# Attention stages of the expert loop at other slots, more weight tiles split on VectorE, query squares scaled on ScalarE, x_lo read from PSUM

## The chip, the core and the metric

The kernel runs on one core of one Trainium2 chip. The metric is the device time in microseconds of one execution. The profiled execution is one more, with a span that the hardware profiler took.

## The reference

16 rows of 128 tokens are looked up in a table (token embedding, 128 wide). Then comes one layer: attention by squared distance, and a soft tree of eight experts. Both take a layer norm without weights of h and add to h.

```python
h = take(tok_w, x)                                  # 16 x 128 x 128
Q, K, V = n(h) @ Wq.T, n(h) @ Wk.T, n(h) @ Wv.T     # heads of 64, V of 128
dist = maximum(q_sq[:, :, None] + k_sq[:, None, :] - 2 * Q @ K.T, 0)
h = h + softmax(-dist / (2 * lam * lam)) @ V        # lam = max(exp(log_lambda), 0.001)
p = sigmoid(n(h) @ rw.T + rb)                       # 7 nodes -> 8 leaf probabilities
y[e] = gelu(n(h) @ w1[e] + b1[e]) @ w2[e] + b2[e]   # 128 -> 512 -> 128, eight experts
h = h + sum_e leaf[e] * y[e]
```

## The kernel before

**Tiling.** The 16 rows of tokens are taken as four groups of four, 512 tokens each. A group's expert part is 16 units: unit u is half of expert u // 2, that is 256 of its 512 hidden columns. Every product of the experts is made in fp32r from high and low parts: x_hi, x_lo, w_hi, w_lo, g_hi, g_lo, three matmuls of 512 columns each (hi by hi, hi by lo, lo by hi). `up(g, u)` on TensorE writes the hidden values of a unit to a bank pair `hid` in six matmuls; ScalarE's `gelu` makes g_full, and the high part g_hi as a copy; VectorE's `split` makes g_lo by a subtraction, and g_hi as well for units 1, 6, 9, 10 and 15; `down(g, u)` on TensorE is six matmuls into bank `y`. After two units VectorE's `mix` multiplies an expert's output by its leaf values leaf_bc, and GpSimd's `add` sums into acc. After the last add, `sum_turn` turns acc and VectorE's `finish` adds it to h.

**Order.** Each engine runs its own queue in the order in which the code is written; there is no scheduler. Each has a loop over groups g and slots s of 0 to 15. In slot s TensorE runs up(g, s+2) and down(g, s); the other engines run gelu and split of unit s+2. In slots 14 and 15 the unit is unit 0 or 1 of the next group n = g+1. Between these, for g of 0 to 2, stand the attention stages of group n, hung on slots by lines such as `if s == 8: probs_turned(c)`, where c is the next group's chunk. An instruction that waits for a semaphore holds all behind it on its engine.

**Stages of the next group.** GpSimd gathers four rows of h from the table (`gather`). VectorE's `moments(0, c)` makes the norm's statistics, GpSimd's `inverse_deviation` the power -1/2, VectorE's `normalize` the rows xn. TensorE's `norm_turn` turns them and ScalarE's `turned` copies them to xn_t. `keys_queries`, `values_queries`, `scores` (TensorE), `keys`, `query_squares`, `values` (ScalarE), `queries`, `query_norms`, `shifts` (VectorE) lead to the exponentials of `softmax` (ScalarE), which has another function table than gelu: a table load stands ahead of it and another behind it. `probs_turn` (TensorE), `probs_turned` (VectorE, prob_t) and `attend` (both) end the attention. `moments(1, c)` and the same chain again give the expert input: `input_high` (x_hi) and `expert_input` (x_t) on ScalarE, `input_low` (x_lo) on VectorE. `router` (TensorE), `router_bias` (VectorE, z), `router_tanh` (ScalarE, th), `leaves` (VectorE, four small operations), `leaf_turn` (TensorE) and `leaves_turned` (ScalarE, leaf_t) make the leaf values, which the DMA queue of SyncE writes to memory and reads back spread over all partitions (leaf_bc).

**Weights.** 16 tiles of 128 by 512 (w1 and w2 of each expert) come in by DMA in the opening. ScalarE makes each w_hi (`weights_high`), GpSimd w_lo of 14 of them (`weights_low`), VectorE of two; these run on through group 0. up and down of group 0 wait for them.

**Opening.** Group 0 goes through the attention in two halves of two rows (`first`, `second`), before the loop. Matmuls on the identity (`fill`) keep TensorE busy in the gaps.

Banks pa[0] and pa[1] of PSUM serve all stages of the next group.

## Time and profile before

| what | value |
|---|---|
| median of 3 runs | 247.2 us (246.39 to 248.79) |
| profiled execution, its own time | 248.63 us |
| its span | 246.8 us |
| TensorE matmul busy | 221.9 us, 90% of the span |
| VectorE busy | 183.4 us, 74% |
| ScalarE busy | 174.1 us, 71% |
| GpSimd busy | 92.6 us, 38% |
| mean granted clock of TensorE | 0.986 |

The span is the profiled execution from its first instruction to its last; its own time has some 1.8 us around it. PE is TensorE's matmuls, PEld its weight loads, DVE is VectorE, ACT ScalarE, POOL GpSimd, SP SyncE. L644 is line 644 of the kernel before. "Idle before" is how long the engine had nothing running ahead of an instruction, and the releaser is whom it waited for.

### The profile page before, as it was taken

The page shows a single profiled execution, that of the slowest core. Times are in us where ns is not written, and L with a number is a line of the kernel's source. Part 1 is how long each engine was busy: PE and PEld are TensorE (multiplying, and loading weights), DVE is VectorE, ACT ScalarE, POOL GpSimd, SP SyncE. Part 2 cuts the span into 40 slices and gives each one's busy share as a digit, 9 for nine tenths or more (in the row PEclk, how much of TensorE's full clock was granted, in tenths as well). Part 3 has the DMA queues.
Part 4 walks back from the last instruction along what each step waited for, and adds up shares of the span by engine and source line. Part 5 has one row for each costly group of instructions (what it writes and reads, how often), then busy time and mean ns, then how long its engine had stood idle before and what let it go on. Part 6 is the DMA issues. An engine that isn't in the chain of part 4 may idle for free.

```text
span 246.8 us, 3065 instructions
## 1 busy us (share of the span) xinstructions
PE 221.9 (90%) x1032; PEld 177.8 (72%) x1032; DVE 183.4 (74%) x331; ACT 174.1 (71%) x262; POOL 92.6 (38%) x74
## 2 busy tenths in 40 slices
PE   1986898999987799899999899999999899999993
PEld 0764776788865688688886677788887678888881
DVE  2668576899896779577696779668696776868684
ACT  2276599889866188777977398777977488786850
POOL 4664612768615954022205934022215410222222
PEclk9999799999999799999999999999999999999999
DMA  2599008000000018200000019100000029000001
GB/s 59 142 314 279 3 3 336 5 3 0 0 0 0 13 35 310 72 1 4 1 0 0 24 35 328 43 3 0 0 1 0 3 50 336 0 0 3 0 0 43
DMA packets 11261, 15.11 MB, mean 61 GB/s; under 512 B 1311, under 2 KB 7918, under 8 KB 11246
## 3 DMA queue, kind: packets, MB, share of 16 engines
q1 hardware_dynamic: 10558, 13.87, 17.1%
q0 software_dynamic: 512, 1.05, 1.7%
q8 instruction: 8, 0.13, 0.2%
q14 instruction: 7, 0.06, 0.1%
q10 hardware_dynamic: 176, 0.01, 0.0%
HBM read 13.81 MB, written 1.11 MB: 60 GB/s over the span
## 4 chain that ended last, share of the span: by engine, by line
PE 55%; DVE 21%; ACT 11%; POOL 6%; issue 4%; SPq 1%; DMA 1%; ACTq 0%; DVEq 0%
PE hid L849 9%; PE hid L845 8%; PE hid L846 8%; PE y L872 8%; PE y L873 7%; PE y L877 7%; DVE g_lo L644 6%; ACT g_full L458 5%; DVE xn L558 3%; POOL acc L353 3%; POOL rstd_attn L340 2%; DVE h L600 2%; PE pa L783 2%; DVE g_hi L642 2%; PE pa L797 2%
## 5 line engine op out<-in xcount | busy, mean ns | idle before, releaser
L644 DVE TENSOR_TENSOR g_lo<-g_full,g_hi 128x1024 fp32r<-128x1024 f32 x64 | 87.8, 1373 | 27.0 <-ACT g_hi L466 26.3
L458 ACT ACTIVATE g_full<-hid,small_t 128x512 f32<-128x512 f32 x128 | 85.2, 687 | 24.1 <-PE hid L849 18.0
L353 POOL TENSOR_TENSOR acc<-acc,part 128x512 f32<-128x512 f32 x27 | 41.3, 1530 | 119.5 <-DVE part L654 119.5
L845 PE MATMUL hid<-x_hi,w_hi 128*128 128x512 f32 (+1 forms) x132 | 53.8, 408 | 0.8 <-ACT x_hi L442 0.8
L849 PE MATMUL hid<-x_lo,w_hi 128*128 128x512 f32 (+1 forms) x132 | 52.2, 396 | 2.6 <-DVE x_lo L611 2.6
L872 PE MATMUL y<-g_hi,w_hi 128*128 128x512 f32 x128 | 52.1, 407 | 1.6 <-issue 1.6
L846 PE MATMUL hid<-x_hi,w_lo 128*128 128x512 f32 (+1 forms) x132 | 51.4, 389 | 0.0
L873 PE MATMUL y<-g_hi,w_lo 128*128 128x512 f32 x128 | 51.1, 400 | 0.0
L466 ACT ACTIVATE g_hi<-g_full 128x1024 fp32r<-128x1024 f32 x44 | 46.7, 1060 | 1.4
L877 PE MATMUL y<-g_lo,w_hi 128*128 128x512 f32 x128 | 40.9, 401 | 0.9 <-DVE g_lo L644 0.9
L849 PEld LDWEIGHTS hid<-x_lo,w_hi 128*128 128x128 f32 x132 | 25.3, 192 | 9.0 <-DVE x_lo L611 3.8
L845 PEld LDWEIGHTS hid<-x_hi,w_hi 128*128 128x128 f32 x132 | 25.4, 193 | 6.3 <-ACT x_hi L442 0.9
L877 PEld LDWEIGHTS y<-g_lo,w_hi 128*128 128x128 f32 x128 | 24.1, 190 | 7.7 <-DVE g_lo L644 2.1
L872 PEld LDWEIGHTS y<-g_hi,w_hi 128*128 128x128 f32 x128 | 24.3, 190 | 6.9 <-issue 1.7
L846 PEld LDWEIGHTS hid<-x_hi,w_lo 128*128 128x128 f32 x132 | 25.5, 193 | 4.6
L873 PEld LDWEIGHTS y<-g_hi,w_lo 128*128 128x128 f32 x128 | 24.4, 191 | 5.5
L346 POOL TENSOR_TENSOR w_lo<-w_raw,w_hi 128x512 fp32r<-128x512 f32 x14 | 23.1, 1665 | 12.0 <-DVE xn L558 10.5
L642 DVE CAST g_hi<-g_full 128x1024 fp32r<-128x1024 f32 x20 | 16.7, 837 | 7.3 <-ACT g_full L458 7.0
L654 DVE SCALAR_TENSOR_TENSOR part<-y,small_t,leaf_bc 128x512 f32<-128x512 f32 x27 | 20.1, 745 | 0.1
L333 POOL DMA_INDIRECT h<-in_L_tok_w_dram,ids_cols x16 | 16.9, 1056 | 6.0 <-issue 3.3
L404 ACT ACTIVATE w_hi<-w_raw 128x512 fp32r<-128x512 f32 x16 | 9.6, 624 | 3.4 <-DMA w_raw<-in_L_ffn_w_dram 3.4
L783 PE MATMUL pa<-ident,xn 128*128 128x128 f32 x28 | 4.9, 294 | 7.4 <-DVE xn L558 7.4
(118 smaller groups left out, 190.0 us busy)
## 6 DMA issues: line engine op xcount, KB each, us to landing
leaf_bc<-leaf_scratch SPq DMA_DIRECT2D x16, 512.0 KB, 5.5
w_raw<-in_L_ffn_w_dram SPq DMA_DIRECT2D x16, 256.0 KB, 5.9
out_dram<-h SPq DMA_DIRECT2D x3, 256.0 KB, 2.2
h<-in_L_tok_w_dram,ids_cols POOLq DMA_INDIRECT x16, 2.6
out_dram<-h SPq DMA_DIRECT2D x2, 128.0 KB, 1.9
wv_rows<-in_L_attn_Wv_dram SPq DMA_DIRECT2D x1, 64.0 KB
leaf_scratch<-leaf_t SPq DMA_DIRECT2D x4, 16.0 KB, 1.4
wkq_rows<-in_L_attn_Wk_dram SPq DMA_DIRECT2D x1, 32.0 KB
```

The costliest lines, as they stand in the source:

```text
L346: nc.gpsimd.tensor_tensor(lo_tile(t), raw_tile(t), hi_tile(t).bitcast(f32), ALU.subtract).then_inc(w_lo_pool, 1)
L353: nc.gpsimd.tensor_tensor(acc[:, :], acc[:, :], part[:, e % 2, :], ALU.add).then_inc(added, 1)
L458: last = nc.scalar.activation(g_full[:, u % 2, t * N:(t + 1) * N], hid[u % 2][:, t * N:(t + 1) * N], ACT.Gelu, bias=b1_t(e, kp * UT + t))
L466: nc.scalar.activation(g_hi[:, u % HS, :], g_full[:, u % 2, :], ACT.Copy).then_inc(g_hi_act, 1)
L642: dve.tensor_copy(g_hi[:, u % HS, :], g_full[:, u % 2, :]).then_inc(g_hi_dve, 1)
L644: dve.tensor_tensor(g_lo[:, u % HS, :], g_full[:, u % 2, :], g_hi[:, u % HS, :].bitcast(f32), ALU.subtract).then_inc(g_lo_done, 1)
L845: mm(dst, w_hi, x_hi[:, toks], start=True, stop=False)
L846: mm(dst, w_lo, x_hi[:, toks], start=False, stop=False)
L849: return mm(dst, w_hi, x_lo[:, toks], start=False, stop=True)
L872: mm(dst, w2_hi[:, e, k, :], g_hi[:, u % HS, t * N:(t + 1) * N], start=k == 0, stop=False)
L873: mm(dst, w2_lo[:, e, k, :], g_hi[:, u % HS, t * N:(t + 1) * N], start=False, stop=False)
L877: last = mm(dst, w2_hi[:, e, k, :], g_lo[:, u % HS, t * N:(t + 1) * N], start=False, stop=k == KT - 1)
```

## The change

The stages of the next group stand at other slots, and in another order inside a slot, on all four engines. The ones that matter most:

- ScalarE runs softmax behind gelu(8) (slot 6) and no longer behind gelu(9) (slot 7); input_high in slot 13 behind gelu(15), and expert_input, which now waits for x_lo in every group, in slot 14; router_tanh in slot 15 and leaves_turned in slot 0 of the next group.
- TensorE runs norm_turn(0) and scores and probs_turn ahead of down of their slot and no longer behind it; router in slot 14 behind up(n, 0), and leaf_turn in slot 0 of the next group. keys_queries of groups 2 and 3 waits for finish of the group before the last.
- VectorE runs input_low in slot 13 ahead of split(15), from the PSUM bank; router_bias in slot 15; moments(0) of the group after next in slot 15 (it was slot 0), normalize(0) in slot 1 (slot 0 for g = 0) ahead of the split; leaves in slot 0 of the next group, finish in slot 2. query_norms is one reduction, since ScalarE squares the queries with a scale of sqrt(1 / (2 lam^2)).
- GpSimd issues the gathers in slots 12, 13 (two) and 14. Its w_lo run closer together, and three of the opening wait until a normalize is done.
- VectorE makes w_hi of tiles 12 to 15, in slots 2 and 7 of group 0; ScalarE makes the others, more of them ahead of the loop.
- In the opening TensorE runs the eight matmuls on x_hi of the first half, and then its four on x_lo.

```diff
@@ GpSimd: opening and loop
-            weights_low((2,))
+            weights_low((2, 3))
...
             inverse_deviation(1, first)
-            weights_low((3,))
+            pool.wait_ge(ln_done[1], first.turn)
+            weights_low((4,))
             inverse_deviation(1, second)
-            pool.wait_ge(ln_done[1], len(HALVES))
-            weights_low((4, 5))
...
-            later_tiles = {2: (6,), 3: (7, 8), 4: (9,), 5: (10,), 6: (11,), 7: (12,), 8: (13,), 9: (14,), 12: (15,)}
+            pool.wait_ge(ln_done[1], second.turn)
+            weights_low((5,))
+            inverse_deviation(0, whole(1))
+            pool.wait_ge(ln_done[0], whole(1).turn)
...
+            later_tiles = {0: (6,), 1: (7,), 2: (8,), 3: (9,), 4: (10,), 5: (11,), 6: (12,), 7: (13,), 8: (14,), 9: (15,)}
+            gathers = {12: (0,), 13: (1, 2), 14: (3,)}
...
                 for s in range(U):
-                    if n < G and s == 0:
-                        inverse_deviation(0, whole(n))
...
-                        pool.wait_ge(ln_done[0], last_turn(n))
+                    if n < G and s == 11:
+                        inverse_deviation(1, whole(n))
+                    if n + 1 < G and s == 15:
+                        inverse_deviation(0, whole(n + 1))
                     if s % 2 == 0 and s > 2:
                         add(g, s // 2 - 1)
-                    if n < G and s == 10:
-                        inverse_deviation(1, whole(n))
                     if g == 0 and s in later_tiles:
                         weights_low(later_tiles[s])
-                    if n + 1 < G and s >= 12:
-                        gather((n + 1) * GB + s - 12, gathered_group[n])
+                    if n + 1 < G and s in gathers:
+                        for b in gathers[s]:
+                            gather((n + 1) * GB + b, gathered_group[n])
@@ ScalarE: loop
-                    if c and s == 3:
-                        turned(c)
-                    if c and s == 13:
+                    if c and s == 14:
                         expert_input(c)
-                        input_high(c)
-                    if c and s == 14:
-                        router_tanh(n)
...
                         gelu(n, s + 2 - U)
-                    if c and s == 3:
-                        keys(c)
-                        query_squares(*c.pairs[0])
-                        values(*c.pairs[0])
-                    if c and s == 4:
-                        query_squares(*c.pairs[1])
-                        values(*c.pairs[1])
-                    if c and s == 7:
-                        softmax(c)
-                    if c and s == 15:
-                        leaves_turned(n)
+                    if s == 0 and g > 0:
+                        leaves_turned(g)
+                    if c:
+                        if s == 2:
+                            turned(c)
+                        if s == 3:
+                            keys(c)
+                            query_squares(*c.pairs[0])
+                            values(*c.pairs[0])
+                        if s == 4:
+                            query_squares(*c.pairs[1])
+                            values(*c.pairs[1])
+                        if s == 6:
+                            softmax(c)
+                        if s == 13:
+                            input_high(c)
+                        if s == 15:
+                            router_tanh(n)
@@ VectorE: loop
+                    if s == 0 and g > 0:
+                        leaves(g)
+                        mix(g - 1, E - 1)
+                    if s == 2 and g > 0:
+                        finish(g - 1)
+                    if g == 0 and s == 2:
+                        weights_high((12, 13))
+                    if g == 0 and s == 7:
+                        weights_high((14, 15))
                     if s == 3:
                         mix(g, 0)
-                    if s % 2 == 0 and s > 2:
+                    if s % 2 == 0 and s > 2 and s != 10:
                         mix(g, s // 2 - 1)
-                    if s == 0 and g > 0:
-                        mix(g - 1, E - 1)
                     if c:
+                        if s == 1 and g > 0:
+                            normalize(0, c)
                         if s == 4:
                             queries(c)
-                            query_norms(*c.pairs[0])
                         if s == 5:
-                            query_norms(*c.pairs[1])
-                        if s == 6:
+                            query_norms(c)
...
                         if s == 11:
                             normalize(1, c)
-                        if s == 14:
+                        if s == 13:
                             input_low(c)
+                        if s == 15:
                             router_bias(n)
-                            leaves(n)
+                    if n + 1 < G and s == 15:
+                        moments(0, whole(n + 1))
...
                         split(n, s + 2 - U)
-                    if s == 1 and g > 0:
-                        finish(g - 1)
-                    if c and s == 0 and g > 0:
-                        moments(0, c)
-                    if c and s == 1:
+                    if s == 9:
+                        mix(g, 4)
+                    if g == 0 and s == 0:
                         normalize(0, c)
@@ TensorE: opening and loop
-                    up_tile(u, t, tokens(first), first.turn if u == 0 and t == 0 else 0)
+                    up_high(u, t, tokens(first))
+            pe.wait_ge(x_lo_ready, first.turn)
+            for u in range(2):
+                for t in range(UT):
+                    up_low(u, t, tokens(first))
...
                     if c:
+                        if s == 2:
+                            norm_turn(0, c)
...
                             values_queries(*c.pairs[0])
+                        if s == 5:
+                            scores(c)
+                        if s == 8:
+                            probs_turn(c)
...
                     if s != U - 2:
                         down(g, s)
-                    if g == 0 and s == 0:
-                        leaf_turn(0)
+                    if s == 0:
+                        leaf_turn(g)
...
                     if c:
-                        if s == 2:
-                            norm_turn(0, c)
                         if s == 4:
                             values_queries(*c.pairs[1])
-                        if s == 5:
-                            scores(c)
-                        if s == 8:
-                            probs_turn(c)
                         if s == 12:
                             norm_turn(1, c)
-                        if s == 13:
+                        if s == 14:
                             router(n)
-                        if s == 15:
-                            leaf_turn(n)
```

The first place is VectorE's queue at the border of groups 1 and 2. Names: part is mix(6) of the old group, g_lo and the cast g_hi are units 0 and 1, z, side and leaf the router's small operations, stats_attn and moment_attn the moments of group 3. Before:

```order
L654 SCALAR_TENSOR_TENSOR part<-y,small_t,leaf_bc 128x512 [waits added,leaf_spread3,down_done]
L611 TENSOR_TENSOR x_lo<-x_t,x_hi 128x512 [waits x_t_ready,x_hi_ready]
L617 TENSOR_TENSOR z<-pa,rb_bc 128x28 [waits router_done]
L626 TENSOR_SCALAR side<-th 128x28 [waits th_ready]
L627 TENSOR_SCALAR side<-th 128x28
L629 TENSOR_TENSOR leaf<-side 128x16 [waits side_ready]
L632 TENSOR_TENSOR leaf<-leaf,side 128x4x8 [waits leaf2_ready]
L644 TENSOR_TENSOR g_lo<-g_full,g_hi 128x1024 [waits g_hi_act]
L642 CAST g_hi<-g_full 128x1024 [waits down_done,gelu_done]
L644 TENSOR_TENSOR g_lo<-g_full,g_hi 128x1024 [waits g_hi_dve]
```

The same place now, from the mix of expert 6 on:

```order
L664 SCALAR_TENSOR_TENSOR part<-y,small_t,leaf_bc 128x512 [waits added,leaf_spread3,down_done]
L654 TENSOR_TENSOR g_lo<-g_full,g_hi 128x1024 [waits g_hi_act]
L627 TENSOR_TENSOR z<-pa,rb_bc 128x28 [waits router_done]
L562 BN_STATS stats_attn<-h 128x6 [waits gathered_group3]
L562 BN_STATS stats_attn<-h 128x6 x3
L566 BN_AGGR moment_attn<-stats_attn 128x2 [waits ln_stats_attn]
L566 BN_AGGR moment_attn<-stats_attn 128x2 x3
L569 TENSOR_SCALAR veps_attn<-moment_attn 128x4 [waits ln_moments_attn]
L652 CAST g_hi<-g_full 128x1024 [waits down_done,gelu_done]
L654 TENSOR_TENSOR g_lo<-g_full,g_hi 128x1024 [waits g_hi_dve]
L636 TENSOR_SCALAR side<-th 128x28 [waits th_ready]
```

x_lo has moved to in front of this piece, the moments of group 3 with their wait for the gathers stand ahead of unit 1, and the leaves behind it.

The second is ScalarE's queue in group 1 from gelu(8) on, g_full being the two halves of a gelu, and prob the softmax. Before:

```order
L458 ACTIVATE g_full<-hid,small_t 128x512 [waits g_lo_done,up_done]
L458 ACTIVATE g_full<-hid,small_t 128x512 [waits up_done]
L466 ACTIVATE g_hi<-g_full 128x1024 [waits down_done,gelu_done]
L458 ACTIVATE g_full<-hid,small_t 128x512 [waits g_lo_done,up_done]
L458 ACTIVATE g_full<-hid,small_t 128x512 [waits up_done]
L428 ACT_TABLE_LOAD
L428 ACTIVATE prob<-pa,shift,lam 128x128 [waits shift_ready]
L428 ACTIVATE prob<-pa,shift,lam 128x128 x3
L458 ACT_TABLE_LOAD [waits g_lo_done]
L458 ACTIVATE g_full<-hid,small_t 128x512 [waits up_done] x2
```

Now:

```order
L473 ACTIVATE g_full<-hid,small_t 128x512 [waits g_lo_done,up_done]
L473 ACTIVATE g_full<-hid,small_t 128x512 [waits up_done]
L480 ACTIVATE g_hi<-g_full 128x1024 [waits down_done,gelu_done]
L444 ACT_TABLE_LOAD
L444 ACTIVATE prob<-pa,shift,lam 128x128 [waits shift_ready]
L444 ACTIVATE prob<-pa,shift,lam 128x128 x3
L473 ACT_TABLE_LOAD [waits g_lo_done]
L473 ACTIVATE g_full<-hid,small_t 128x512 [waits up_done] x2
```

The softmax with its two table loads has moved ahead of a gelu, that of unit 9. VectorE's rows for g_hi(9), g_lo(9), mix(3) and prob_t stand in the same order in both.

The third is GpSimd's queue at the end of group 1: acc are the adds, h the gathers. Before:

```order
L353 TENSOR_TENSOR acc<-acc,part 128x512 [waits added,mixed]
L333 DMA h<-in_L_tok_w_dram,ids_cols 128x128 x2
L353 TENSOR_TENSOR acc<-acc,part 128x512 [waits added,mixed]
L333 DMA h<-in_L_tok_w_dram,ids_cols 128x128 x2
L353 TENSOR_TENSOR acc<-acc,part 128x512 [waits added,mixed]
L340 TENSOR_TENSOR rstd_attn<-veps_attn,neg_half 128x4 [waits ln_var_attn]
```

Now:

```order
L364 TENSOR_TENSOR acc<-acc,part 128x512 [waits added,mixed]
L341 DMA h<-in_L_tok_w_dram,ids_cols 128x128 x3
L364 TENSOR_TENSOR acc<-acc,part 128x512 [waits added,mixed]
L341 DMA h<-in_L_tok_w_dram,ids_cols 128x128
L348 TENSOR_TENSOR rstd_attn<-veps_attn,neg_half 128x4 [waits ln_var_attn]
```

The add of expert 6 is now ahead of the last gather alone.

## Rows read from the trace of the kernel before

**Rows 1.** Stretches: engine busy times (instructions), granted clock, DMA share, GB/s

```profile
92.50:147.00 54.50, 51.87 (x245) 41.76 (x244) 41.20 (x77) 41.25 (x61) 18.20 (x13) 1.00 0.15 49
```

**Rows 2.** The chain of waits in the last group: start, length, what

```profile
207.94 0.46 PE y L877 x2
...
210.73 0.47 PE y L877 x2
```

**Rows 3.** TensorE's timeline: start, length, what, idle before and its releaser

```profile
41.33 0.66 PE L783 MATMUL pa<-ident,xn 128*128 128x128 f32 x4 [1.21 <-DVE xn L558]
...
72.19 0.73 PE L877 MATMUL y<-g_lo,w_hi 128*128 128x512 f32 x2 [0.90 <-DVE g_lo L644]
...
77.28 0.65 PE L783 MATMUL pa<-ident,xn 128*128 128x128 f32 x4 [1.56 <-DVE xn L558]
...
83.13 0.76 PE L872 MATMUL y<-g_hi,w_hi 128*128 128x512 f32 x1 [1.63 <-issue]
...
100.31 0.66 PE L783 MATMUL pa<-ident,xn 128*128 128x128 f32 x4 [1.02 <-DVE xn L558]
...
133.75 0.66 PE L783 MATMUL pa<-ident,xn 128*128 128x128 f32 x4 [0.59 <-DVE xn L558]
...
140.95 0.50 PE L849 MATMUL hid<-x_lo,w_hi 128*128 128x512 f32 x1 [1.01 <-DVE x_lo L611]
```

**Rows 4.** The stretch behind the wait before 83.13, columns as in rows 1

```profile
83.10:86.20 3.10, 3.07 (x7) 2.48 (x8) 2.81 (x5) 0.23 (x1) 2.71 (x2) 0.50 0.12 26
```

**Rows 5.** GpSimd's timeline, group 0, slot 12

```profile
81.25 1.78 POOL L346 TENSOR_TENSOR w_lo<-w_raw,w_hi 128x512 fp32r<-128x512 f32 x1
```

**Rows 6.** Timelines of ScalarE, VectorE and TensorE in the opening

```profile
21.31 1.13 ACT L404 ACTIVATE w_hi<-w_raw 128x512 fp32r<-128x512 f32 x2
...
21.61 1.56 DVE L558 TENSOR_SCALAR xn<-h,moment_ffn,rstd_ffn 128x128 f32<-128x128 f32 x2 [0.51 <-POOL rstd_ffn L340]
...
25.28 0.58 PE L849 MATMUL hid<-x_lo,w_hi 128*128 128x256 f32 x1 [0.58 <-DVE x_lo L611]
```

**Rows 7.** TensorE's timeline, group 1: first matmul after up(8)

```profile
113.57 0.40 PE L872 MATMUL y<-g_hi,w_hi 128*128 128x512 f32 x1
```

**Rows 8.** ScalarE's timeline around the softmax of group 1

```profile
114.49 1.06 ACT L466 ACTIVATE g_hi<-g_full 128x1024 fp32r<-128x1024 f32 x1
...
117.28 1.28 ACT L428 ACT_TABLE_LOAD   x1
...
121.39 2.43 ACT L458 ACTIVATE g_full<-hid,small_t 128x512 f32<-128x512 f32 x4
```

**Rows 9.** VectorE's timeline, group 0's g_hi(10), then slots 7 and 8 of group 1

```profile
64.25 1.68 DVE L642 CAST g_hi<-g_full 128x1024 fp32r<-128x1024 f32 x1 [0.89 <-ACT g_full L458]
...
117.29 0.69 DVE L642 CAST g_hi<-g_full 128x1024 fp32r<-128x1024 f32 x1 [0.48 <-ACT g_full L458]
...
118.02 1.22 DVE L644 TENSOR_TENSOR g_lo<-g_full,g_hi 128x1024 fp32r<-128x1024 f32 x1
...
119.16 0.74 DVE L654 SCALAR_TENSOR_TENSOR part<-y,small_t,leaf_bc 128x512 f32<-128x512 f32 x1
...
121.18 0.69 DVE L587 TENSOR_SCALAR prob_t<-pa 128x512 f32<-128x512 f32 x1 [1.28 <-PE pa L814]
```

**Rows 10.** TensorE's timeline, group 1: first matmul after up(15)

```profile
135.63 0.39 PE L872 MATMUL y<-g_hi,w_hi 128*128 128x512 f32 x1
```

**Rows 11.** GpSimd's timeline at the end of group 1: an add, the fourth gather

```profile
135.57 2.19 POOL L353 TENSOR_TENSOR acc<-acc,part 128x512 f32<-128x512 f32 x1 [3.03 <-DVE part L654]
...
143.46 0.94 POOL L333 DMA_INDIRECT h<-in_L_tok_w_dram,ids_cols  x1 [0.30 <-issue]
```

**Rows 12.** The page's DMA issues: last column is us from issue to landing

```profile
h<-in_L_tok_w_dram,ids_cols POOLq DMA_INDIRECT x16, 2.6
```

**Rows 13.** VectorE's timeline: moments of the attention norm, group 2

```profile
150.16 0.86 DVE L545 BATCH_NORM_STATS2 stats_attn<-h 128x6 f32<-128x128 f32 x4
...
151.46 0.17 DVE L552 TENSOR_SCALAR veps_attn<-moment_attn 128x4 f32<-128x4 f32 x1
```

94 lines of the change are left out of this document (55 added, 39 removed).

## Prediction

> **What bounds the kernel now.** I read the stretches first: TensorE is busy 51.87 of 54.50 us in the group from 92.5 us [rows 1]. So TensorE's queue sets the time. The chain of waits gives its bare pace: the last two matmuls of a unit's down part start at 207.94 and 210.73, 2.79 us apart [rows 2]. A unit is six matmuls up and six down, so each half costs 1.40 us, one matmul 0.233. An edit is then worth only what it adds to or takes from TensorE's idle time. TensorE's timeline lists those [rows 3], and they are all that there are after 31 us, but for 1.04, 0.53 and 0.99 us at 154.86, 188.33 and 195.53, the same three waits one group later than 100.31, 133.75 and 140.95. Together 10.5 us, and one of them has a sequel. The "issue" wait of 1.63 us before 83.13 ends when GpSimd's w_lo of the last weight tile, started at 81.25 and 1.78 us long [rows 5], ends at 83.03. That is its releaser. Behind it the granted clock is 0.50 (the lower of the two levels, 1.2 GHz) for 3.10 us [rows 4]; half of that, 1.55 us, is lost. The other idle times of 0.6 to 1.56 us after 31 us have the full clock behind them.
>
> **What goes.** Four terms.
> (a) The last w_lo comes at slot 9 instead of 12 and its high part is cast earlier, in VectorE. Its consumer comes at slot 14. Gone: 1.63 + 1.55 = 3.2 us. The four casts that VectorE takes over fall in slots 2 and 7 of group 0, where the two table loads of ScalarE's softmax leave it idle; the dropped floor products pay for the rest. I put them at nothing; without that cover they cost at most four times half of a g_hi of 1024 columns (0.69), 1.4 us.
> (b) x_lo is made in front of split(15) and waits for x_hi alone. Count from R, the end of up(15), which is 135.63 before [rows 10]. Gelu of unit 15 ends at R+0.9, x_hi at R+1.5, x_lo at R+2.2; TensorE asks for it after down(13), down(14) and two matmuls, at R+3.3. The waits of 1.01 and 0.99 us go: 2.0 us. Next behind it is x_hi, asked for at R+2.8, 1.3 us spare.
> (c) The attention norm's rows are ready earlier, by a unit in group 0 and by about a slot in groups 1 and 2, since moments and normalize have moved up. norm_turn itself comes 1.4 us earlier on TensorE. Of 1.21, 1.02 and 1.04 us [rows 3] I leave 0.3 in group 0 (keys_queries now waits for xn_t behind gelu(4)): 3.0 us.
> (d) In the opening, xn took 1.56 us for two pieces because a w_lo ran on GpSimd beside it [rows 6]; GpSimd now waits until xn is made. In ScalarE a third w_hi (0.57 us) fills the way to x_hi, which still comes some 0.65 us earlier. TensorE runs eight high matmuls before it asks for x_lo, so the 0.58 us before 25.28 goes [rows 6], and the second half's turn follows sooner. Between 0.6 and 2.2 us, taken as 1.8.
>
> **What comes: the softmax before gelu(9).** Let T be the end of up(8), 113.57 before [rows 7]; the scores move inside TensorE's queue without changing T. ScalarE: gelu(8) ends at T+0.9, its g_hi at T+2.0 (114.49 + 1.06) [rows 8]. Now softmax follows at once: table load, four exponentials and a table load again take from 117.28 to 121.39, 4.1 us [rows 8], so gelu(9) ends at T+7.35, its own 1.25 us included. VectorE's order stays g_hi(9), g_lo(9), mix(3), prob_t, and before it ran the first three while ScalarE did the softmax: from 117.29 to 119.9, with 1.28 us idle in front of prob_t [rows 9]. Now they start after the softmax: T+7.4, then 0.73, 1.14, 0.75 and 0.69 us [rows 9], prob_t at T+10.7. TensorE gets to attend after down(6), up(9), down(7), up(10), the turn of the probabilities (0.42), down(8) and up(11), at T+8.9. It waits 1.8 us. The lag runs on to the second norm: VectorE is 1.55 us late there, while TensorE, held back 1.8, has its old wait of 0.59 cut to 0.3. In group 0 g_hi(10) started at 64.25 [rows 9] after 0.89 us of idling, measured from T half a microsecond later than in group 1, and TensorE had 0.90 us at 72.19 to take a lag up with: 1.05 there. (e) = 1.05 + 1.55 + 1.55 = 4.15 us more.
>
> **What comes: the leaves behind the gathers.** VectorE's order at the border of groups 0 and 1, and of 1 and 2, is now z, moments of the group after next, g_hi(1), g_lo(1), leaves; and TensorE asks for the leaves right behind down(n,0). TensorE from R: down 13 and 14, up 0, router 0.8, up 1, down 15, up 2, down 0, so the leaf turn is due at R+10.6. VectorE has z at R+7.5 and then waits for four gathers. GpSimd issues three, then add(6), then the fourth. Before, the fourth was issued at 143.46, R+7.8 [rows 11], and add(6) stood between the second and third; now g_lo(n,0) of VectorE falls on that add, and an add beside a g_lo took 2.19 us [rows 11] where one alone takes 1.3. So it is issued at R+7.7 to R+8.7. A gather takes 2.6 us to land [rows 12]: moments start at R+10.3 to R+11.2, take 1.45 us [rows 13], then 0.73 + 1.14 us for unit 1 [rows 9] and four small dependent operations of 0.17 us with their gaps [rows 13], 0.7 us. Leaves are there at R+14.3 to R+15.3, and up to R+16 if the inverse deviation on GpSimd holds the first small one. TensorE waits 3.7 to 5.4 us; I take 4.3, near the low end, which the traced issue time supports. If no operation of GpSimd were stretched it would still be 2.2. Behind this wait stand up(n,3) and everything after it. Twice: (f) = 8.6 us. Group 3 has no moments and no gathers in front: leaves at R+10.1, nothing.
> The leaf values reach leaf_bc some 7 us after the turn; mix(n,0) in slot 3 comes 9 us after it, so this stays hidden.
>
> **The clock behind it.** No row shows an idle time of 4 us among dense matmuls. The nearest are 1.63 us, with half clock behind it [rows 4], and 1.56 us, without. This one is over twice the first, so I count the drop: (g) = 2 × 1.55 = 3.1 us, bounds 0 and 3.1. The Trainium skill, "TensorE: Matmul & The Clock Gate", Part 1, says that the throttled state is the default and activity releases it; by that rule the drop comes at both waits, and the three at attend may or may not have it. For the gather, the Trainium skill, "DMA: Bandwidth & Descriptors", "Anatomy of one DMA — SWDGE (gpsimd) path", has a fit of 2.0 us plus bytes over 436 thousand: an estimate of 2.15 us for 64 KB, against the 2.6 of the row, so by the page each leaf wait would be 0.45 shorter and the result 0.9 less. The row decides.
>
> **Sum.** -3.2 - 2.0 - 3.0 - 1.8 + 4.15 + 8.6 + 3.1 = +5.85 us. On the profiled span of 246.8 that gives 252.7, with 1.8 around it 254.5 against 248.6 for that execution. The median of the runs is 247.2, which the same difference takes to 253.0.
>
> **Rivals.**
> 1. The gathers have landed when VectorE gets there. The point is R+7.5: if the fourth is issued before R+4.9, the leaf wait is 0.9 to 1.5 us and the clock stays. -10.0 + 4.15 + 2.4 = -3.4: 243.8, faster. Against it stands the issue time of [rows 11] and that add(6) waits for mix(6), which is behind x_lo and split(15). 15%.
> 2. The waits come at their lower end, 2.2 each, with no drop: -5.85 + 4.4 = -1.4, 245.8. 12%.
> 3. The wait is 4.3 but the clock holds: +2.75, 250.0. 18%.
> 4. The clock falls after attend as well, or GpSimd's work holds VectorE longer: +1.55 for each of three, up to 257.7. 13%.
> 5. VectorE gets round prob_t and the leaves some way that I don't see; all that goes, goes: 237. 5%.
> Forecast, 37%: its own range is 250.5 to 255. The range of 8 in 10 takes in rivals 2 to 4 and the edge of 1: 244 to 258. Faster by over 1% (what a measurement of this kernel tells from no change): 0.19; within 1%: 0.18; slower: 0.63.
>
> **What the profile after would show.** A wait of TensorE before each attend, released by prob_t, near 1.8 us, three times; a wait of about 4 us before the second and third leaf turn, released by the last leaf product, with VectorE idle before the moments and a DMA as its releaser; half clock behind; no idle before the first x_lo matmul of groups 2 and 3, none at the first norm's turn of groups 1 and 2, and no 1.63 us at slot 14 of group 0. The prediction is wrong if VectorE's moments at the border start without a wait, or if prob_t starts before gelu(9) is split.

## The result, and the profile after

The changed kernel takes 254.62 us (median of 4 runs, 253.86 to 255.16) against 248.00 for the kernel before beside it (246.39 to 251.38): ratio 1.029, 95% interval 1.022 to 1.036. It is slower. (The ratios leave out executions over 1.5% above the fastest of the same kernel, which show a lower clock; here that is one of the kernel before, 251.38 us.) Its profiled execution took 254.6 us with a span of 252.8, which is 6.0 more than before.

TensorE's timeline of the changed kernel, rows with an idle time (start, duration, then in brackets the idle time and its releaser), answers to [rows 3]:

```profile
62.27 1.16 PE L845 MATMUL pa<-v,prob_t 128*128 128x129 f32 x8 [1.60 <-DVE prob_t L602]
74.85 0.66 PE L805 MATMUL pa<-ident,xn 128*128 128x128 f32 x4 [1.56 <-DVE xn L575]
91.71 0.29 PE L856 MATMUL pa<-ident,leaf 128*32 128x128 f32 x1 [4.19 <-DVE leaf L642]
123.29 1.16 PE L845 MATMUL pa<-v,prob_t 128*128 128x129 f32 x8 [1.59 <-DVE prob_t L602]
134.89 0.66 PE L805 MATMUL pa<-ident,xn 128*128 128x128 f32 x4 [0.67 <-DVE xn L575]
151.72 0.39 PE L856 MATMUL pa<-ident,leaf 128*32 128x128 f32 x1 [4.15 <-DVE leaf L642]
184.00 1.16 PE L845 MATMUL pa<-v,prob_t 128*128 128x129 f32 x8 [1.59 <-DVE prob_t L602]
```

Five rows are new: three attend stages that wait 1.6 us for prob_t, and two leaf turns that wait 4.2 us for the last leaf product. What was to go is gone: no wait at the first norm's turn (41.33, 100.31 and 154.86 before), none for x_lo (140.95, 195.53), none at slot 14 (83.13). After 31 us only 0.21 us at 44.43, 0.69 at 195.61 and 1.30 at 249.17 are left beside these rows. The last is TensorE's wait ahead of the final transposes. It is 1.30 before as well, at 243.16, where the prediction's list left it out; it changes no difference.

The stretches behind the two leaf turns (length, busy time of the five engines, then the granted clock) answer to [rows 4]:

```profile
92.00:94.00 2.00, 2.00 (x6) 1.52 (x6) 2.00 (x3) 0.94 (x2) 1.63 (x1) 0.50 0.03 8
94.00:96.00 2.00, 2.00 (x8) 1.58 (x7) 1.41 (x4) 1.38 (x3) 0.56 (x1) 0.68 0.52 176
...
153.00:155.00 2.00, 2.00 (x6) 1.52 (x6) 2.00 (x4) 0.98 (x2) 1.57 (x1) 0.50 0.10 33
155.00:157.00 2.00, 2.00 (x8) 1.52 (x6) 0.91 (x3) 1.46 (x2) 0.00 (x0) 0.57 0.86 274
157.00:159.00 2.00, 2.00 (x14) 1.69 (x13) 1.34 (x2) 0.77 (x2) 0.00 (x0) 1.00 1.06 414
```

The clock is at its lower level until about 95.3 and 156.6 us. VectorE's timeline shows both causes. First the softmax ahead of gelu(9) in group 1, answering to [rows 9]; then the border to group 2, answering to [rows 13]:

```profile
120.02 0.69 DVE L652 CAST g_hi<-g_full 128x1024 fp32r<-128x1024 f32 x1 [4.17 <-ACT g_full L473]
120.75 1.23 DVE L654 TENSOR_TENSOR g_lo<-g_full,g_hi 128x1024 fp32r<-128x1024 f32 x1
121.89 0.74 DVE L664 SCALAR_TENSOR_TENSOR part<-y,small_t,leaf_bc 128x512 f32<-128x512 f32 x1
122.55 0.68 DVE L602 TENSOR_SCALAR prob_t<-pa 128x512 f32<-128x512 f32 x1
...
142.95 2.35 DVE L654 TENSOR_TENSOR g_lo<-g_full,g_hi 128x1024 fp32r<-128x1024 f32 x1 [1.56 <-ACT g_hi L480]
145.22 0.17 DVE L627 TENSOR_TENSOR z<-pa,rb_bc 128x28 f32<-128x28 f32 x1
147.68 0.87 DVE L562 BATCH_NORM_STATS2 stats_attn<-h 128x6 f32<-128x128 f32 x4 [2.29 <-DMA h<-in_L_tok_w_dram,ids_cols]
...
149.08 0.69 DVE L652 CAST g_hi<-g_full 128x1024 fp32r<-128x1024 f32 x1
149.81 1.23 DVE L654 TENSOR_TENSOR g_lo<-g_full,g_hi 128x1024 fp32r<-128x1024 f32 x1
...
151.45 0.21 DVE L642 TENSOR_TENSOR leaf<-leaf,side 128x32 f32<-128x32 f32 x1
```

VectorE idles 4.17 us while ScalarE does the softmax, and only then starts the row that ends in prob_t. At the border it idles 2.29 us for the gathers. The releaser is the fourth gather, in GpSimd's timeline of group 1, beside the add ahead of it ([rows 11]):

```profile
136.71 2.20 POOL L364 TENSOR_TENSOR acc<-acc,part 128x512 f32<-128x512 f32 x1 [3.03 <-DVE part L664]
...
142.90 1.30 POOL L364 TENSOR_TENSOR acc<-acc,part 128x512 f32<-128x512 f32 x1
144.37 1.77 POOL L341 DMA_INDIRECT h<-in_L_tok_w_dram,ids_cols  x1 [0.16 <-issue]
```

The span's difference can be read between events that stand at the same place in both: the up of the opening's second half, and the second norm's turn of each group.

| stretch, until | before | after | change | of what |
|---|---|---|---|---|
| second half's up | 28.68 | 26.05 | -2.63 | the opening |
| second norm, group 0 | 77.28 | 74.85 | +0.20 | -1.21 norm, -0.90 lag, +1.60 attend, +0.21; 0.50 in no idle row |
| second norm, group 1 | 133.75 | 134.89 | +3.57 | -1.63 w_lo and -1.55 clock, -1.02 norm, +4.19 leaves and +1.5 clock, +1.59 attend, +0.08; 0.4 in no row |
| second norm, group 2 | 188.33 | 195.61 | +6.14 | -1.01 x_lo, -1.04 norm, +4.15 leaves and +2.2 clock, +1.59 attend, +0.16; 0.1 in no row |
| end of the span | 246.8 | 252.8 | -1.28 | -0.99 x_lo; 0.3 in no row |

The changes add up to +6.0. The 0.50 of group 0 lies at two waits that the timeline lists with no idle time, since the listed lengths of matmuls in a row overlap. The first norm's turn starts at 36.14 us, just behind VectorE's xn (34.97 + 1.11) and 0.45 behind the matmul ahead of it; the keys' matmuls start at 39.67, just behind ScalarE's xn_t (39.04 + 0.58) and 0.49 behind the one ahead. The pace of such a step elsewhere is 0.23. The two clock figures come from the early-gathers kernel below: from the leaf turn to the second norm, idle times taken off, it needs 39.4 us in groups 1 and 2 at the full clock, the changed kernel 40.9 and 41.6.

### The profile page after: what moved, and what is told of

It is laid out like the page before. It is cut to its first block, busy times and chain, and to the rows that moved or that the text cites. A ratio compares the mean times of both kernels' runs of the same rounds, so it can differ in the third digit from the quotient of the medians.

```text
span 252.8 us, 3056 instructions
## 1 busy us (share of the span) xinstructions
PE 223.1 (88%) x1032; PEld 177.8 (70%) x1032; DVE 182.5 (72%) x324; ACT 171.8 (68%) x258; POOL 94.6 (37%) x74
## 3 DMA queue, kind: packets, MB, share of 16 engines
q0 software_dynamic: 512, 1.05, 1.6%
HBM read 13.81 MB, written 1.11 MB: 59 GB/s over the span
## 4 chain that ended last, share of the span: by engine, by line
PE 43%; DVE 24%; ACT 11%; POOL 11%; issue 5%; DMA 5%; DVEq 0%; ACTq 0%; POOLq 0%
DVE g_lo L654 7%; PE y L903 6%; PE hid L872 6%; PE hid L877 6%; PE y L904 6%; PE hid L873 6%; PE y L908 6%; POOL acc L364 5%; DMA h<-in_L_tok_w_dram,ids_cols 4%; ACT g_full L473 4%; DVE g_hi L652 3%; POOL h L341 3%; DVE part L664 2%; DVE xn L575 2%; POOL rstd_ffn L348 2%
## 5 line engine op out<-in xcount | busy, mean ns | idle before, releaser
L364 POOL TENSOR_TENSOR acc<-acc,part 128x512 f32<-128x512 f32 x27 | 42.5, 1575 | 128.0 <-DVE part L664 127.9
L903 PE MATMUL y<-g_hi,w_hi 128*128 128x512 f32 x128 | 52.9, 413 | 0.2 <-DVE acc L664 0.2
L652 DVE CAST g_hi<-g_full 128x1024 fp32r<-128x1024 f32 x20 | 17.4, 871 | 10.4 <-ACT g_full L473 10.1
L341 POOL DMA_INDIRECT h<-in_L_tok_w_dram,ids_cols x16 | 18.4, 1150 | 5.9 <-issue 3.4
L575 DVE TENSOR_SCALAR xn<-h,moment_ffn,rstd_ffn 128x128 f32<-128x128 f32 x16 | 4.6, 343 | 7.5 <-POOL rstd_ffn L348 7.5
L419 ACT ACTIVATE w_hi<-w_raw 128x512 fp32r<-128x512 f32 x12 | 7.1, 622 | 3.2 <-DMA w_raw<-in_L_ffn_w_dram 3.2
```

Of the source, the lines that this page charges most:

```text
L341: nc.gpsimd.indirect_dma_start(out=h[:, b, :], out_offset=None, in_=tok_w, in_offset=bass.IndirectOffsetOnAxis(ap=ids_cols[:, b:b + 1], ax ...
L364: nc.gpsimd.tensor_tensor(acc[:, :], acc[:, :], part[:, e % 2, :], ALU.add).then_inc(added, 1)
L903: mm(dst, w2_hi[:, e, k, :], g_hi[:, u % HS, t * N:(t + 1) * N], start=k == 0, stop=False)
```

## The experiments

Twelve kernels ran; ratios are to the kernel before, timed on the same chip. Spans are of the profiled executions, to be held against 246.8 before and 252.8 changed.

**Moments back behind the leaves.** VectorE's moments and GpSimd's inverse deviation of groups 2 and 3 go back to slot 0.

```
-                    if n + 1 < G and s == 15:
-                        moments(0, whole(n + 1))
...
                         mix(g - 1, E - 1)
+                        if c:
+                            moments(0, c)
...
-                    if n + 1 < G and s == 15:
-                        inverse_deviation(0, whole(n + 1))
+                    if n < G and g > 0 and s == 0:
+                        inverse_deviation(0, whole(n))
```

> The changed kernel with one move undone: the moments of the attention norm of the group after next stand behind the leaves and the last mix again, and the inverse deviation behind them on GpSimd. If the leaves came late because they stood behind moments that wait for gathers, the two waits of TensorE before the leaf turn (4.19 and 4.15 us) fall to 0 to 0.3, the half clock behind them goes too (some 4.1 us), and the norm's turn may get a wait of up to 0.5 us back in two groups: span 240 to 241.5 us against 252.8. If the leaves are late for a cause of their own (router, tanh and leaf turn in later slots), a wait of over 1 us stays at each leaf turn and the span is over 245.

Measured: 244.61 us, ratio 0.985 (0.980 to 0.990), span 242.8, mean clock 0.999. TensorE's two leaf waits, and the first norm's wait that came back in groups 1 and 2:

```profile
88.23 0.28 PE L856 MATMUL pa<-ident,leaf 128*32 128x128 f32 x1 [0.40 <-DVE leaf L642]
93.45 0.65 PE L805 MATMUL pa<-ident,xn 128*128 128x128 f32 x4 [0.33 <-DVE xn L575]
...
143.47 0.28 PE L856 MATMUL pa<-ident,leaf 128*32 128x128 f32 x1 [0.35 <-DVE leaf L642]
```

10.0 us go by moving one stage. The leaf waits and the clock behind them are 12.0 us in the changed kernel; 0.75 are still there and 0.33, twice, is new, which leaves 10.6. Another 0.3 is an opening that ended later (the second half's up at 26.36). The last 0.3 is in no row. The span is 1.3 above what I expected: the four small waits are 1.4 us in all, of which the upper end of my range held 1.0; the clock behind the leaf waits was worth 3.7 and not 4.1; and 0.6 are the opening and what is in no row.

**Gathers earlier.** The moments stay where the change put them; GpSimd issues two gathers at slot 11 and two at slot 12.

```
-            gathers = {12: (0,), 13: (1, 2), 14: (3,)}
+            gathers = {11: (0, 1), 12: (2, 3)}
```

> The changed kernel with the gathers alone moved, to slots 11 (two) and 12 (two), so that the fourth is issued some 4 us earlier and has landed before VectorE gets to the moments. The order on VectorE stays. If the gathers make up most of the wait, it falls from 4.2 to about 1 us at each leaf turn (moments, split of unit 1 and leaves still stand in a row) and the clock stays up: span 242 to 244. If the order on VectorE alone makes the wait, it stays above 3 us and the span above 250.

Measured: 244.47 us, ratio 0.985 (0.980 to 0.990), span 242.7. TensorE at the leaf turns:

```profile
88.64 0.28 PE L856 MATMUL pa<-ident,leaf 128*32 128x128 f32 x1 [0.65 <-DVE leaf L642]
...
143.77 0.28 PE L856 MATMUL pa<-ident,leaf 128*32 128x128 f32 x1 [0.65 <-DVE leaf L642]
```

No first norm's wait comes back. Two different edits, each of which takes the leaves out from behind VectorE's wait for the gathers, give the same 10 us. That wait, passed on in VectorE's order, is the cause of the leaf waits.

**Softmax one unit later**, behind gelu(9).

```
-                        if s == 6:
+                        if s == 7:
                             softmax(c)
```

> The changed kernel with softmax behind gelu(9) again on ScalarE, nothing else moved; the turn of the probabilities stays ahead of down(8). If the wait before attend came from the split of unit 9 between softmax and prob_t, it goes (1.60, 1.59, 1.59 us), and a wait of about 0.5 us comes at the turn of the probabilities, which is now due before the exponentials are done: 1.0 us less for each of three groups, a little more or less at the second norm, span 249 to 250.5. If softmax itself were late, this would make the wait before attend longer and the span over 254.

Measured: 250.32 us, ratio 1.008 (1.004 to 1.012), span 248.1: 4.7 less. TensorE in groups 0 and 1:

```profile
58.27 0.66 PE L838 MATMUL pa<-ident,prob 128*128 128x128 f32 x4 [0.83 <-ACT prob L444]
61.89 1.16 PE L845 MATMUL pa<-v,prob_t 128*128 128x129 f32 x8 [0.17 <-DVE prob_t L602]
74.49 0.66 PE L805 MATMUL pa<-ident,xn 128*128 128x128 f32 x4 [1.56 <-DVE xn L575]
...
118.95 0.65 PE L838 MATMUL pa<-ident,prob 128*128 128x128 f32 x4 [0.83 <-ACT prob L444]
```

The attend waits go (0.17 us is left in group 0), and with them the second norm's waits of groups 1 and 2. In their place stands 0.83 us before the probabilities' turn, three times. The idle rows make up 3.4 of the 4.7 us. Another 0.7 is clock: behind the second leaf turn it was at its lower level for 3.4 us here (until about 153.2) and for 4.9 in the changed kernel. No row ties that to the softmax.

**prob_t ahead of g_hi(9).** The softmax stays early, and VectorE makes prob_t before it waits for gelu(9).

```
-                        if s == 8:
+                        if s == 7:
                             probs_turned(c)
```

> The changed kernel with prob_t ahead of the split of unit 9 and the mix of expert 3 on VectorE; softmax stays early. If those stand in the way, the wait before attend goes altogether, 1.6 us in each of three groups, and the second norm's wait changes by under 0.5 us, since the lag there goes with it: span 247.5 to 249. If the wait came from the exponentials or from TensorE's turn, prob_t ahead of the split changes nothing and the span stays at 252 to 253.

Measured: 253.49 us, ratio 1.020 (1.015 to 1.026), span 252.5: 0.3 less, where 3.8 or more were expected; the median is 1.1 less, since the profiled execution was this kernel's slowest of four. All three attend waits are gone. TensorE's rows in group 1 show what came instead:

```profile
129.33 0.73 PE L908 MATMUL y<-g_lo,w_hi 128*128 128x512 f32 x2 [0.38 <-DVE g_lo L654]
134.41 0.66 PE L805 MATMUL pa<-ident,xn 128*128 128x128 f32 x4 [1.55 <-DVE xn L575]
```

VectorE starts g_hi(9) no sooner (119.87 us), since ScalarE hands over gelu(9) when it did. Its lateness goes past attend and arrives at g_lo(10) and at the second norm, where 0.67 became 1.55. The idle rows are 1.8 us less in all, against 4.8 for the attend waits alone. The half clock behind the leaf turns cost 1.2 more, 2.2 and 2.7 us by the count of the table, and the opening ended 0.3 later; that is why the span shows so little. My expectation failed on taking the attend wait for the damage: it was the first place where VectorE's late row showed.

**The two that paid, together.**

```
-            gathers = {12: (0,), 13: (1, 2), 14: (3,)}
+            gathers = {11: (0, 1), 12: (2, 3)}
...
-                        if s == 6:
+                        if s == 7:
                             softmax(c)
```

> Two changes to the changed kernel at once: the gathers of the next but one group issued earlier (two at slot 11, two at slot 12) and the softmax behind gelu(9). Alone they took 10.1 and 4.7 us off the profiled span of 252.8. If the two causes are separate, as my theory has it (one wait is VectorE's for the gathers, the other VectorE's for gelu(9)), they add: span 238.0, median near 239.5. Rival: the later softmax delays ScalarE in slots 9 to 13, x_hi of the next group comes later and the leaf wait of 0.65 grows; then the span stays above 240. A wait of 0.83 us before the turn of the probabilities, three times, should be left, and 1.56 before the second norm of group 0.

Measured: 240.28 us, ratio 0.971 (0.965 to 0.978), span 238.6. That is 0.6 above the plain sum of the spans. The later softmax's 4.7 us held 0.7 of clock behind a leaf wait, which the early gathers had already given back, while this run's opening ended 0.69 later than the changed kernel's, and those of the two runs 0.38 and 0.10 later (26.74, 26.43 and 26.15 against 26.05). The medians add within 0.1 us: 240.2 by their sum, 240.28 measured. So the two causes are separate.

**The probabilities' turn behind down(8)**, on top of these two.

```
-                        if s == 8:
-                            probs_turn(c)
...
                         down(g, s)
+                    if c and s == 8:
+                        probs_turn(c)
```

> The kernel with both changes (early gathers, softmax behind gelu(9)), and TensorE asks for the probabilities' turn behind down(8) instead of ahead of it. Down(8) takes 1.4 us, the wait of ScalarE's last exponential was 0.83 us, three times: it goes, 2.5 us, and the span is 235.5. Rival: prob_t comes later with the turn, so that the attend stage waits for VectorE instead; it was 0.17 us short in group 0 and has 1.4 us less between the turn and attend, but the turn itself ends only 0.57 us later, so 0.2 to 0.7 us may come back each time: span 236 to 238.

Measured: 239.64 us, ratio 0.969 (0.963 to 0.976), span 237.8: 0.8 less, of which 0.5 is an opening that ended sooner, so the rival's case. The 0.83 us went three times, but in group 0 attend waits 1.22 us, and the second norms of groups 1 and 2 wait 0.66 and 0.57 again. Group 0's wait is VectorE's:

```profile
55.86 2.94 DVE L679 CAST w_hi<-w_raw 128x512 fp32r<-128x512 f32 x2
58.72 0.68 DVE L652 CAST g_hi<-g_full 128x1024 fp32r<-128x1024 f32 x1
...
61.24 0.68 DVE L602 TENSOR_SCALAR prob_t<-pa 128x512 f32<-128x512 f32 x1
```

The two casts of slot 7 take 2.94 us and stand straight ahead of g_hi(9), with no idle time between. Beside GpSimd's w_lo each takes 1.47 us. The forecast put all four such casts at nothing, covered by the wait for the softmax, and at 1.4 us at most, half a g_hi of 0.69 each; without that cover they are on the path, and groups 1 and 2, which lack them, don't wait at attend.

**The second norm's inverse deviation ahead of add(4)**, on top.

```
-                    if n < G and s == 11:
+                    if n < G and s == 10:
                         inverse_deviation(1, whole(n))
```

> As the kernel before it in this list, and GpSimd makes the second norm's inverse deviation ahead of add(4) at slot 10 instead of behind it at slot 11. In group 0 VectorE idled 2.18 us for it and TensorE 1.56 us at the norm's turn, because the add beside a VectorE operation took 2.2 us and stood in front. With it gone the 1.56 us go: span 234, median 235.5. Rival: add(4) now comes later and mix(6) waits for the sum, so that less than 0.5 us is gained.

Measured: 236.59 us (236.53 to 237.01), ratio 0.957 (0.950 to 0.964), span 234.8. This is the best version. It is 3.0 us shorter than the kernel ahead of it, where 1.6 were expected: the second norm's wait of group 0 fell from 1.62 to 0.29, and those of groups 1 and 2 (0.66 and 0.57) went as well, which I had not counted. What TensorE still waits for after 31 us, beside 0.19 at 44.60 and 1.30 before the last transposes:

```profile
61.99 1.16 PE L845 MATMUL pa<-v,prob_t 128*128 128x129 f32 x8 [1.23 <-DVE prob_t L602]
73.29 0.66 PE L805 MATMUL pa<-ident,xn 128*128 128x128 f32 x4 [0.29 <-DVE xn L575]
86.62 0.28 PE L856 MATMUL pa<-ident,leaf 128*32 128x128 f32 x1 [0.65 <-DVE leaf L642]
138.79 0.28 PE L856 MATMUL pa<-ident,leaf 128*32 128x128 f32 x1 [0.65 <-DVE leaf L642]
```

**TensorE kept busy through its wait.** The changed kernel with transposes ahead of the leaf turn of groups 1 and 2.

```
                     if s == 0:
+                        if g > 0 and c:
+                            pe.wait_ge(z_ready, g + 1)
+                            for _ in range(35):
+                                turn(pa[0][:, P:2 * P], ident[:, :], ident[:, :])
                         leaf_turn(g)
```

> The changed kernel, with 35 transposes of the identity into an unused part of a PSUM bank ahead of the leaf turn in groups 1 and 2, so that TensorE runs through most of its wait of 4.2 us. They leave no value behind that anything reads. This tells the clock from the wait. If the granted clock falls because TensorE idles, it now stays at the full level, the leaf turn comes no earlier, and the span falls by the cost of the half clock alone, about 3.7 us: 249. If transposes don't hold the clock, or if it falls for another cause behind the wait, the span stays at 252.8. If the fill runs longer than the wait the leaf turn comes up to 1 us later each time.

Measured: 251.33 us, ratio 1.016 (1.009 to 1.023), span 249.6, mean clock 1.00. TensorE at the first leaf turn, then the stretch behind it:

```profile
87.76 3.98 PE L997 MATMUL pa<-ident 128*128 128x128 f32 x35
92.14 0.29 PE L856 MATMUL pa<-ident,leaf 128*32 128x128 f32 x1 [0.40 <-DVE leaf L642]
```

```profile
92.00:94.00 2.00, 1.85 (x9) 1.57 (x10) 2.00 (x4) 1.11 (x3) 1.19 (x1) 1.00 0.03 8
```

The leaf turn comes no earlier, the clock stays, and the span is 3.2 us shorter, 3.6 with an opening that ended 0.4 later. So of the 12 us that the two leaf waits cost, 3.6 are the clock's.

**The first term alone**: the kernel before, the last w_lo one slot earlier.

```
-            later_tiles = {2: (6,), 3: (7, 8), 4: (9,), 5: (10,), 6: (11,), 7: (12,), 8: (13,), 9: (14,), 12: (15,)}
+            later_tiles = {2: (6,), 3: (7, 8), 4: (9,), 5: (10,), 6: (11,), 7: (12,), 8: (13,), 9: (14,), 11: (15,)}
```

> The kernel before, with the low part of the last weight tile made at slot 11 of group 0 instead of slot 12: one number. It tests the first term alone. The 1.63 us that TensorE waited for it at 83.13 go, and with them the half clock behind, 1.55 us: 3.2 us, span 243.6 instead of 246.8. Rival: the half clock was not the wait's doing, or the 1.56 us wait at 77.28 is enough to bring it: then 1.6 us, span 245.2. If the earlier tile only delays add(5) and the next wait, nothing.

Measured: 247.36 us, ratio 0.999 (0.994 to 1.003), so no difference; span 245.1. VectorE's xn of the second norm, first before and then here, with GpSimd's w_lo(15) beside it; then TensorE at the norm's turn and at the opening's two halves:

```profile
76.11 1.12 DVE L558 TENSOR_SCALAR xn<-h,moment_ffn,rstd_ffn 128x128 f32<-128x128 f32 x4 [2.18 <-POOL rstd_ffn L340]
```

```profile
74.92 1.25 POOL L346 TENSOR_TENSOR w_lo<-w_raw,w_hi 128x512 fp32r<-128x512 f32 x1
...
74.98 2.06 DVE L558 TENSOR_SCALAR xn<-h,moment_ffn,rstd_ffn 128x128 f32<-128x128 f32 x4 [2.17 <-POOL rstd_ffn L340]
```

```profile
23.39 0.44 PE L783 MATMUL pa<-ident,xn 128*128 128x128 f32 x2 [1.02 <-DVE xn L558]
...
27.59 0.39 PE L845 MATMUL hid<-x_hi,w_hi 128*128 128x256 f32 x1 [0.47 <-ACT x_hi L442]
...
77.09 0.66 PE L783 MATMUL pa<-ident,xn 128*128 128x128 f32 x4 [2.49 <-DVE xn L558]
```

The 1.63 us at slot 14 are gone. But w_lo(15) now runs on GpSimd beside xn, four pieces take 2.06 us instead of 1.12, TensorE waits 2.49 instead of 1.56, and the half clock comes behind that wait (0.63 and 0.52 in the stretches of 78 to 82 us). Of the 1.7 us by which the span is shorter, 1.1 is the opening, which the edit does not touch: from the first half's turn to the second half's up it took 4.20 us here and 5.46 before, with the same waits in front, because the clock stayed at its full level (in the trace of before it was 0.71 at 24 to 26 and 0.50 at 26 to 28 us). The edit itself is worth the other 0.6, of 3.2 expected, and the medians don't tell even that from nothing.

**The second term undone** in the best version: x_lo behind split(15).

```
-                        if s == 13:
-                            input_low(c)
...
                         split(n, s + 2 - U)
+                    if c and s == 13:
+                        input_low(c)
```

> The best kernel so far (early gathers, softmax behind gelu(9), late turn of the probabilities, early inverse deviation; span 234.8) with x_lo put back behind split(15). It tests the second term by undoing it: TensorE should wait about 1.0 us at the first x_lo matmul of groups 2 and 3, and by the forecast's count 0.6 to 1.0 us in group 1: span 236.8 to 237.8. Rival: split(15) comes earlier by x_lo's 0.7 us, and the leaf waits of 0.65 us shrink by what the x_lo waits add: span below 236.2.

Measured: 240.49 us, ratio 0.971 (0.966 to 0.976), span 238.5: 3.7 more. TensorE's x_lo rows:

```profile
80.05 0.51 PE L877 MATMUL hid<-x_lo,w_hi 128*128 128x512 f32 x1 [1.17 <-DVE x_lo L621]
...
133.20 0.51 PE L877 MATMUL hid<-x_lo,w_hi 128*128 128x512 f32 x1 [0.69 <-DVE x_lo L621]
...
186.37 0.50 PE L877 MATMUL hid<-x_lo,w_hi 128*128 128x512 f32 x1 [0.72 <-DVE x_lo L621]
```

The listed idle times are 2.6 us, the opening ended 0.25 later, and 0.8 to 0.9 us are in no idle row, which put the span above my range of 236.8 to 237.8. The matmul behind such a wait takes 0.51 us and the one ahead of it shows its full 0.40, where matmuls in a row start 0.23 apart: about 0.3 us per wait is lost beside the idle time that is listed. So x_lo's early place is worth some 3.5 us in this version, over three waits; the term counted two, by their idle rows. The other parts "in no row" of the table may be of the same kind; that is not shown.

**The opening, two edits** on the best version: GpSimd's w_lo(4) without its wait for xn, and x_lo asked for after two matmuls instead of eight.

```
-            pool.wait_ge(ln_done[1], first.turn)
             weights_low((4,))
```

> The best kernel so far, with one wait of GpSimd in the opening taken out, as in the kernel before: a w_lo now runs beside VectorE's xn. It tests what the opening term is made of. By the forecast's count only waits go: xn takes 1.56 us instead of 0.60 for two pieces, the first up comes 1.0 us later, and all of it is 1.0 us: span 235.8. By what I now think the trace of before shows, half of the term is the clock: TensorE idles 1.0 us for xn, and the granted clock falls to 0.50 at about 25 us for some 3 us: another 1.2 to 1.7 us on top, span 236.8 to 237.5, with the clock row of 24 to 28 us at 0.50.

```
                     up_high(u, t, tokens(first))
+                    if u == 0 and t == 0:
+                        pe.wait_ge(x_lo_ready, first.turn)
+                    up_low(u, t, tokens(first))
```

> The best kernel so far, with the first half's matmuls of units 0 and 1 in the order of the kernel before: high, low, high for each tile, so that x_lo is asked for after two matmuls instead of eight. x_lo is ready 0.9 us behind x_hi, so TensorE waits 0.5 to 0.6 us there. The first half's block ends that much later, but the second half's xn is what comes next (TensorE waits 0.35 us for it), so 0.2 to 0.3 us are left: span 235.0 to 235.1. If this wait is what brings the half clock in the opening, 1.5 us more: 236.6.

Measured: spans 234.9 and 235.1, medians 236.67 and 236.80. The second is as expected: TensorE waits 0.47 for x_lo, 0.3 is left, the clock stays. The first didn't bring about what it was to test: w_lo(4) waited for ScalarE's w_hi until 22.07 us, when xn (0.60 for both pieces) was nearly made. So what keeps xn short in the changed opening is not the wait that I took for it. The traces point to w_lo(3): before, it ran from 21.56 us beside xn, and in the changed kernel it stands ahead of the first inverse deviation and has ended by 20.0. That step was not tried by itself.

## Why the prediction came out as it did

The forecast was 253.0 with a range of 244 to 258; measured 254.6. The two new waits came where they were put, by the releasers that were named. Two terms of the sum were too small, (d) by 0.8 us and (g) by 0.6, and as one is a gain and the other a loss they nearly cancel: between the profiled spans the sum came out at 6.0, where 5.85 was said. That closeness is in part luck. The median is 1.6 above the forecast; the sum was worked out on an execution 1.4 us above the median of its kernel, whose runs spread.

- **(f)** The leaf turn was to be due at R+10.6 and to come 4.3 us late; R is 136.77 after, TensorE was free for it at R+10.8 and waited 4.15. Moments began at R+10.9 (R+10.3 to R+11.2 said) and the leaves were there at R+14.9, so the path held. Two steps on it were off and made up for each other. The add ahead of the fourth gather was to be stretched to 2.19 us by a g_lo; it took 1.30, and the g_lo beside it took 2.35 instead of 1.22, so the gather was issued at R+7.6, just ahead of the R+7.7 to R+8.7 said. And 3.3 us, not 2.6, lay between that issue and the moments; the page after lists 3.0 from issue to landing against 2.6 before [rows 12]. Two experiments show the cause.
- **(e)** Attend waits 1.60, 1.59 and 1.59 where 1.8 was said, the norm behind it 0.67 and 0.69 where 0.3 was: 4.1 in sum, 4.15 said. By groups it is 0.7, 1.67 and 1.75 where 1.05, 1.55 and 1.55 were said, so here too the errors offset. prob_t ended at T+10.6 (T+10.7 said; T is 112.61 after).
- **(g)** was too small, and its bound of 3.1 as well. The low clock lasted 3.5 and 4.9 us, not 3.1 and 3.1 as behind the shorter wait of [rows 4]; it cost 3.7 by comparison of stretches and 3.6 by the fill.
- **(d)** was too small: 2.6 against 1.8, above its bound of 2.2. The count held only the waits. I had not read the clock of the opening: it was at half from about 25 to 28 us before. The run that changed only w_lo(15) has the same opening without the drop, 1.26 us shorter. So part of this term is luck of the profiled execution.
- **(b)** went as said by its idle rows, 2.0. A wait for x_lo costs some 0.3 us beside its idle time, as undoing it in the best version showed, so 2.0 is low.
- **(c)** The idle rows that went are 3.27. In group 0 two short waits that no idle row lists came back, 0.5 us at the first norm's turn and at the keys, where 0.3 was kept: 2.8 against 3.0 said.
- **(a)** went in full in the changed kernel, 3.2. But its edit alone, one slot earlier, bought 0.6 by the spans and nothing clear of the noise: there the tile collides with xn. In the changed kernel the tile is at slot 9, clear of xn; that place was not tried by itself. The cost of VectorE's casts was put at nothing. The two of slot 2 stand ahead of mix(0) with no idle time between and are probably the 0.21 at 44.43. The two of slot 7 cost nothing while VectorE waits for the softmax and about 1.2 us once it doesn't, as the late-turn kernel shows; its attend wait stands in group 0 alone, which alone has the casts.

Rival 2, waits of 2.2 us, is refuted by the 4.19 and 4.15, and rival 4, a drop after attend, by the full clock behind all three attend waits. Rival 3, a wait without a clock drop, is refuted by the two stretches at 0.50; what it would have given is what the fill kernel shows, 251.3 (250.0 said). Rival 1 is the early-gathers kernel, 244.5 (243.8 said). The Trainium skill, "TensorE: Matmul & The Clock Gate", Part 1, says that the full clock is given for activity; the fill agrees with it, with idle time replaced by transposes and nothing else changed there.

## What to carry to other kernels

When a stage is moved up in an engine's order, look at what it waits for, not only at what it needs to be early for: everything behind it in that order inherits the wait, and here the leaves did, for 4.2 us twice. When a wait seems to be removed, follow the late engine to its next meeting with TensorE; with prob_t moved past the split of unit 9, g_lo(10) and the second norm's turn took up more than half of it (1.8 of 4.8 us saved in idle rows), and the edit that let VectorE start sooner brought nearly twice that (3.4). And try the parts of a slower change apart: with the gathers, the softmax, the probabilities' turn and one inverse deviation at other slots, this one is 4.3% (3.6 to 5.0) faster than the kernel before.

## What the hardware showed that I had not expected

- Behind idle times of 1.0 to 1.6 us the clock fell in some places and not in others. The same opening (idle 1.02, 0.35, 0.58) had half clock behind it in one execution and full clock in another; 1.56 and 1.60 us in the changed kernel, and 1.64 and 1.63 before the second norm's turn in the early-gathers kernel and in the one with both changes, had full clock behind them; 1.63 before 83.13 had half.
- The kernel before spread from 246.2 to 252.0 us over all its runs, the best version, which waits 1.23 us at most between the opening and the last transposes, from 236.5 to 237.0. The mean granted clock goes with it: in the eleven runs of the kernel before beside the last four kernels it was 1.00 at 246.2 and 246.4 us, 0.993 at 247.3 to 247.8, 0.986 at 248.7 to 249.4, and 0.968 to 0.972 at 251.6 to 251.9. What makes it fall in one execution and not in the next is not shown.
- The time at the low clock is not fixed: 3.1 us behind 1.63 idle, 3.5 and 4.9 behind 4.2 in the changed kernel, 3.4 twice behind 4.3 and 4.1 in the one with the softmax later.
- A g_lo of VectorE (128x1024) and an add of GpSimd (128x512) that run beside each other: either can be the one that stretches. Before, the add took 2.19 us beside a g_lo of 1.21; at the border after, the g_lo took 2.35 beside an add of 1.30 and the gather issued behind it.
- 35 transposes of 128x128 in 3.98 us held the clock at its full level.
